# A graph recommender on one core: session items past the table's end are read from 128 copies of its last row

## The chip, the cores and the metric

The kernel runs on one core of one Trainium2 chip. The metric is device time of one execution in microseconds (us); for the kernel before it is 3001.8 us, the median of 3 runs (3000.8 to 3002.34).

## The reference

A graph of N = 12500 items with 128 features each is smoothed twice, and 512 sessions of 50 positions are scored against all items:

```
h = acc = E                                   # (12500, 128) f32
for _ in range(2):
    h = l2norm(segment_sum(adj_val[:, None] * h[adj_col], adj_row, 12500))   # 200000 edges
    acc = acc + h
g = acc / 3
hidden = g[items]                             # items (512, 50); an index past the end reads row 12499
seq = take_along_axis(hidden, alias)          # alias (512, 50), values 0 to 49
hs = sum(seq * mask) / sum(mask)              # mask = inputs != 0
nh = tanh(concat(pos, seq) @ w1)
nh = sigmoid(nh @ glu1.T + b + hs @ glu2.T)
sess = sum((nh @ w2) * mask * seq)            # per session
scores = 12 * l2norm(sess) @ l2norm(g).T      # (512, 12500)
```

The items are drawn per column. 45 of the 50 columns have an upper end near 100000 and 5 near 12480. The table ends at 12499, so about seven draws in eight of the 45 columns lie past it, 78.8% of all gathered indices in the inputs as drawn (88 to 116 of the 128 in one gather). An index past the end is the last row, 12499.

## The kernel before, in words

Two graph layers come first (to about 2600 us). GpSimd (POOL) gathers rows of the table by indirect DMA, 128 rows of 512 bytes each; TensorE (PE) multiplies them with selection matrices that VectorE (DVE) builds, and ScalarE (ACT) copies between them. Edge blocks in the stretch between are taken from a copy of the table in SBUF. When rows are final, they are finished in quads of 512 rows (the last, number 24, has 256). In layer 2 `store_totals` (line 574), on the queue of SyncE (SP), waits for each quad's totals `hrow` and products `mrow` and stores them side by side into the DRAM table `gm_scratch`, rows of 1 KB: columns 0 to 127 the total, 128 to 255 the total times half of `w1`. The last quad is finished alone, after all others, by `finish_quads`.

The session stage follows. POOL waits once for all stores (lines 690 and 691: `g_stored` and `m_stored`), then issues 200 gathers from `gm_scratch` (line 632 holds the call): 4 batches of 128 sessions, 50 positions each, one gather a position, partition p reading the 1 KB row of its own session's item. Even batches land in `arena`, odd ones in `gnat`; batch b+2 may overwrite batch b only when `seq_free` says that b's sums are done (`select`, line 1747). The indices `cidx` are made on DVE during layer 2: `sessions()` (line 1337) casts and clamps the items to 0 to 12499, and `item_step` picks them by alias.

The other engines walk an order written out by hand: 13 slots t a batch, each for one quad of 4 positions (the last slot for 2). In slot t they do two stages of batch b (`glu_quad`, `add_mean`, `sigmoid_quad`, `beta_quad`, `attend`), one score tile of batch b-1 with each, and the first work on quad t of batch b+1: four transposes (`batch_quad`, line 936), four tanh (line 1183), and the masked sum (`mean_quad`, lines 1711 and 1713). Batch b+1's stages begin when its 13 quads have landed and `mean_part` (line 1721) has closed its sum. `select` in slot 8 turns b's sum into the score weights. After the last gather no more first work is left: the last batch's 15 stages, its selection and its 25 score tiles run alone. SP stores the scores, nine DMAs a batch, through four staging buffers.

Of the kernel before, what the change touches and what calls it, by code (L numbers as in the profile page):

```python
# [5 lines left out]
F32, I32, F16 = mybir.dt.float32, mybir.dt.int32, mybir.dt.float16  # L6
# [13 lines left out]
def session_graph_scores(nc, items, inputs, alias, adj_row, adj_col, adj_val, E, pos_emb,  # L20
                         w1, w2, glu1_w, glu1_b, glu2_w, scores):
    P = 128
    N, D = E.shape
# [54 lines left out]
    QB = 4  # L78
    QR = QB * P
    QUADS = -(-N // QR)  # L80
# [3 lines left out]
    NROWS = (QUADS - 1) * QR + QB_LAST * P  # L84
# [23 lines left out]

    h1_dram = nc.dram_tensor("h1_scratch", (NROWS, D), F32, kind="Internal").ap()

    gm_dram = nc.dram_tensor("gm_scratch", (NROWS, 2 * D), F32, kind="Internal").ap()

    with ExitStack() as ctx:
        def sb(name, shape, dt=F32):
# [28 lines left out]
        take = carve(arena)  # L143
# [20 lines left out]
        lane = take(1)  # L164
        minus_lane = take(1)
        plus_one = take(1)
        nwin_i, nwide_i = (take(NG, 1).bitcast(I32) for _ in range(2))
        fold = take(HALF)
        folded = take(PART * P).rearrange("p (a s) -> p a s", a=PART)
# [304 lines left out]
        def rows_of(dram, q, n):  # L474
            return dram[bass.ds(q * QR, n * P), :].rearrange("(b p) d -> p b d", p=P)
# [34 lines left out]
        def _(sp):  # L510
# [59 lines left out]
            def store_rows(q, i, n):  # L570
                sp.wait_ge(n_h, q + 1)
                sp.dma_start(rows_of(h1_dram, q, n), hrow[:, 0:n, :]).then_inc(h_stored, 16)

            def store_totals(q, i, n):
                sp.wait_ge(n_add, q + 1)
                if n == QB:
                    sp.dma_start(erow, rows_of(E, q, n)).then_inc(loaded["Erow"], 16)
                else:
                    sp.dma_start(erow[:, 0, :], E[(FB - 1) * P:FB * P, :]).then_inc(loaded["Erow"], 16)
                    sp.dma_start(erow[0:LASTB, 1, :], E[FB * P:N, :]).then_inc(loaded["Erow"], 16)  # L580
                sp.wait_ge(n_add, q + 2)
                sp.dma_start(rows_of(gm_dram, q, n)[:, :, 0:D], hrow[:, 0:n, :]).then_inc(g_stored, 16)
                sp.wait_ge(q_mrow, q + 2)
                sp.dma_start(rows_of(gm_dram, q, n)[:, :, D:2 * D], mrow[:, 0:n, :]).then_inc(m_stored, 16)

            quads_of(sp, "sp")
            reset_quads(sp)
# [41 lines left out]
        @block.gpsimd  # L629
        def _(pool):  # L630
            def gather(dst, src, index, s):
                nc.gpsimd.indirect_dma_start(dst, None, src, bass.IndirectOffsetOnAxis(ap=index, axis=0)  # L632
                                             ).then_inc(s, 16)

            def gather_group(table, j, use, parts=P, columns=Q):
                pool.wait_ge(idx_ready[j], use + 1)
                pool.sem_inc(pool_go, 1)
                for k in range(columns):
                    gather(gath[0:parts, j * Q + k, :], table, idx_ring[0:parts, j, k:k + 1], landed[j * Q + k])

            slow_groups = pool.alloc_register("pool_slow_groups")
            pool.reg_mov(slow_groups, 0)

            def slow_gathers(table):

                def slow_group(g, c, columns):
                    windows = pool.value_load(nwin_i[0:1, bass.ds(g, 1)], min_val=0, max_val=NB)
                    with pool.If(windows > 0):
                        m = pool.snap(slow_groups, min_val=0, max_val=2 * NG)
                        pool.wait_ge(sl_group, m + 1)  # L650
                        pool.sem_inc(pool_go, 1)
                        nc.gpsimd.tensor_copy(idx_flat[:, 0:columns], col[:, bass.ds(c, columns)]).then_inc(sl_idx, 1)
                        pool.wait_ge(sl_idx, m + 1)
                        pool.sem_inc(pool_go, 1)
                        for k in range(BQ):
                            x = k % columns
                            gather(gath[:, k, :], table, idx_flat[:, x:x + 1], sl_landed)
                        pool.reg_add(slow_groups, slow_groups, 1)

                most = pool.value_load(nmax_i[0:1, 0:1], min_val=0, max_val=NB)  # L660
                with pool.If(most > 0):
                    with pool.Fori(0, ALONE) as g:
                        slow_group(g, g * Q, Q)
                    with pool.Fori(0, PERIODS) as n:
                        for m in range(DIRECT):
                            slow_group(direct_group(n, m), direct_col(n, m), Q)
                        for k in range(PART):
                            slow_group(part_group(n, k), part_col(n, k), BQ)
                    slow_group(NG - 1, REST_COL, Q)

            nc.gpsimd.iota(iota_i, pattern=[[1, P]], base=0, channel_multiplier=0).then_inc(constants_made, 1)
            nc.gpsimd.memset(ident[:, :], 0.0).then_inc(constants_made, 1)
            pool.wait_ge(constants_made, 2)
            nc.gpsimd.affine_select(out=ident[:, :], in_=ident[:, :], compare_op=ALU.not_equal, fill=1.0,
                                    base=0, pattern=[[-1, P]], channel_multiplier=1).then_inc(constants_made, 1)

            for layer, table in enumerate((E, h1_dram)):
                if layer:
                    pool.wait_ge(h_stored, 16 * (QUADS + 1))
                with pool.Fori(0, NDIRECT // SETS) as i:  # L680
                    for j in range(SETS):
                        gather_group(table, j, used(layer, j) + i)
                for j in range(NDIRECT % SETS):
                    gather_group(table, j, used(layer, j) + NDIRECT // SETS)
                gather_group(table, TAIL_SET, used(layer, TAIL_SET) + NDIRECT // SETS, TP, TQ)
                pool.wait_ge(tables_ready, 1)
                pool.wait_ge(acc_done, acc_at(layer, NA))
                slow_gathers(table)

            pool.wait_ge(g_stored, 16 * (QUADS + 1))  # L690
            pool.wait_ge(m_stored, 16 * (QUADS + 1))
            for b in range(NBATCH):
                h = b % 2
                pool.wait_ge(seq_free[h], b // 2 + 1)
                for l in range(L):
                    gather(seqs[h][:, l, :, :].rearrange("p c d -> p (c d)"), gm_dram, cidx[:, b, l:l + 1],
                           got[h][l // QB])
# [534 lines left out]
        def _(dve):  # L1232
# [3 lines left out]
            def mark(ins):  # L1236
                steps[0] += 1
                ins.then_inc(vchain, 1)

            def link(ins):  # L1240
                mark(ins)
                dve.wait_ge(vchain, steps[0])
# [44 lines left out]
            def constants():  # L1287
                dve.wait_ge(constants_made, 3)
                mark(v.memset(place_f, 0.0))
                mark(v.memset(every, 1.0))  # L1290
                mark(v.memset(plus_one, 1.0))
                mark(v.memset(recs_all, 0.0))
                mark(v.tensor_tensor(fold, ident[:, 0:HALF], ident[:, HALF:P], ALU.add))
                mark(v.memset(all_ok[:, :], 1.0))
                mark(v.tensor_copy(pick16, ident[:, :]))
                link(v.tensor_tensor(lane_of, ident[:, :], iota[:, 0:P], ALU.mult))
                link(v.tensor_reduce(lane, lane_of, AX.X, ALU.add))
                mark(v.tensor_scalar(before, iota[:, 0:P], lane[:, 0:1], None, ALU.is_gt))
                mark(v.tensor_tensor(earlier_pairs, iota[:, 0:BQ].unsqueeze(2).broadcast_to([P, BQ, BQ]),
                                     iota[:, 0:BQ].unsqueeze(1).broadcast_to([P, BQ, BQ]), ALU.is_gt))  # L1300
                link(v.tensor_scalar(minus_lane, lane, -1.0, None, ALU.mult))
                dve.sem_inc(constants_made, 1)

# [33 lines left out]
            def sessions():  # L1337
                dve.wait_ge(loaded["sess"], 48)
                mark(v.memset(cidx_f, 0.0))
                mark(v.tensor_copy(item_f, item_i))  # L1340
                mark(v.tensor_copy(ali_f, ali_i))
                link(v.tensor_scalar(mask[:, :, :], inp_i, 0.0, None, ALU.not_equal))
                mark(v.tensor_reduce(cnt[:, :], mask[:, :, :], AX.X, ALU.add))
                link(v.tensor_scalar(pick, item_f, 0.0, float(N), ALU.is_lt, ALU.mult))
                mark(v.reciprocal(rcnt[:, :], cnt[:, :]))
                link(v.tensor_tensor(item_f, item_f, pick, ALU.add))
                link(v.tensor_scalar(item_f, item_f, 0.0, float(N - 1), ALU.max, ALU.min))

            def item_step(i, k, c0):
                here = item_f[:, :, bass.ds(i * CSTEPS + (k - CSTEPS), 1)].broadcast_to([P, NBATCH, L])  # L1350
# [452 lines left out]
```

## Time and profile before

| what | us |
|---|---|
| median of 3 runs | 3001.8 |
| the profiled execution | 3004.46 |
| its span | 3002.7 |
| PE, DVE, ACT, POOL busy in the span | 2578.1, 2150.5, 1654.5, 2125.8 |

The span runs from the first to the last instruction of the profiled execution; 1.8 us lie around it. PE is busy 86% of the span, but the share falls in the last eighth, where the session stage runs. A busy time is no bound by itself: what ends last in each stage has to be read from that stage's own rows.

### The profile page before, as it was taken

Reading aid. Unit: us, or ns where it says so; the run is one execution under the profiler, and the core shown is the slowest. Engines: PE = TensorE matmul, PEld = TensorE weight load, DVE = VectorE, ACT = ScalarE, POOL = GpSimd, SP = SyncE. Lnnn points to the kernel's source line nnn. Section 1 sums busy time; section 2 is a strip of 40 time slices with the busy share of each in tenths; the row PEclk is TensorE's granted clock in tenths of the full one; section 3 lists DMA queues with packets and bytes.
Section 4 is the critical chain, followed back from the end, with each engine's and each line's share of the span. In section 5 each row is a group of like instructions: output and inputs, shape, how many; then the busy total and the mean of one; then the engine's idle time right before and its main releaser. Section 6 shows DMA issues by size and latency. Waiting matters only on the chain.

```text
span 3002.7 us, 99514 instructions
## 1 busy us (share of the span) xinstructions
PE 2578.1 (86%) x36635; PEld 2153.1 (72%) x36636; DVE 2150.5 (72%) x7092; ACT 1654.5 (55%) x3611; POOL 2125.8 (71%) x2040
## 2 busy tenths in 40 slices
PE   3899999999999999995799999998999999626677
PEld 2677777777777787774688878887887888514344
DVE  6788888888888888873377768776776766525455
ACT  1355555555555555552266666675676666513444
POOL 6777777777877777773777777777776777277630
PEclk8799999999999999997699999999999999856789
DMA  7422222112112122124222223222232222199995
GB/s 139 68 50 54 50 51 54 50 50 54 49 50 53 50 53 54 50 53 122 58 65 75 65 65 82 68 72 66 65 81 64 68 71 65 52 93 95 157 151 195
DMA packets 201718, 219.80 MB, mean 73 GB/s; under 512 B 103896, under 2 KB 155186, under 8 KB 201234
## 3 DMA queue, kind: packets, MB, share of 16 engines
q0 software_dynamic: 68224, 146.21, 24.9%
q1 hardware_dynamic: 133010, 67.11, 8.0%
q8 instruction: 308, 5.05, 0.7%
q14 instruction: 176, 1.44, 0.2%
HBM read 168.30 MB, written 44.87 MB: 71 GB/s over the span
## 4 chain that ended last, share of the span: by engine, by line
PE 53%; DVE 14%; POOL 9%; issue 9%; ACT 8%; DMA 4%; DVEq 1%; another core or an unknown queue 0%; SPq 0%; ACTq 0%; POOLq 0%
PE py L735 18%; PE win L714 10%; PE win L747 8%; POOL arena L632 7%; PE py L747 6%; DVE stages L1383 5%; ACT arena L1051 4%; PE pt L774 3%; PE pm L724 3%; POOL gnat L632 3%; DVE arena L1361 2%; DVE temps L1425 2%; ACT stages L1045 2%; DMA gnat<-gm_scratch,cidx 2%; ACT temps L1074 1%
## 5 line engine op out<-in xcount | busy, mean ns | idle before, releaser
L632 POOL DMA_INDIRECT arena<-in_L_rec_E,idx_ring x916 | 1049.7, 1146 | 304.7 <-issue 264.1
L632 POOL DMA_INDIRECT arena<-h_scratch,idx_ring x916 | 882.9, 964 | 333.3 <-issue 312.9
L1383 DVE TENSOR_SCALAR stages<-arena,stages 128x128 f32<-128x128 f32 x2700 | 768.5, 361 | 450.7 <-PE win L747 226.4
L735 PE MATMUL py<-gnat,arena 128*32 128x128 f32 x21600 | 762.6, 280 | 86.8 <-ACT arena L1051 75.4
L735 PEld LDWEIGHTS py<-gnat,arena 128*32 128x32 f32 x21600 | 555.9, 111 | 189.3 <-ACT arena L1051 130.8
L1038 ACT ACTIVATE arena<-pm,stages 128x512 f16<-128x512 f32 (+1 forms) x756 | 485.1, 642 | 233.7 <-PE pm L724 202.7
L747 PE MATMUL win<-stages 128*128 128x128 f32 x3600 | 550.7, 295 | 47.7 <-DVE stages L1383 46.6
L1045 ACT COPY stages<-py 128x512 f32<-128x512 f32 (+1 forms) x756 | 408.4, 540 | 286.9 <-PE py L735 222.6
L747 PEld LDWEIGHTS win<-stages 128*128 128x128 f32 x3600 | 453.8, 196 | 150.2 <-issue 126.2
L1361 DVE TENSOR_SCALAR arena<-arena 128x128 f32<-128x128 f32 x1840 | 499.1, 362 | 74.2 <-PE win L714 46.9
L1051 ACT ACTIVATE arena<-arena,stages 128x512 f32<-128x512 f16 (+1 forms) x756 | 513.2, 679 | 0.1
L714 PE MATMUL win<-arena 128*128 128x128 f32 (+1 forms) x3088 | 431.6, 292 | 78.0 <-DMA arena<-h_scratch,idx_ring 33.8
L714 PEld LDWEIGHTS win<-arena 128*128 128x128 f32 (+1 forms) x3088 | 391.2, 202 | 102.8 <-issue 49.5
L1031 ACT COPY idx_ring<-arena 128x8 int32<-128x8 int32 (+1 forms) x230 | 45.0, 197 | 539.1 <-PE win L714 461.0
L724 PE MATMUL pm<-bcol,stages 128*128 128x128 f16 (+1 forms) x2700 | 280.7, 223 | 0.0
L747 PE MATMUL py<-stages 128*128 128x128 f32 x1800 | 267.4, 289 | 0.0
L747 PEld LDWEIGHTS py<-stages 128*128 128x128 f32 x1800 | 219.8, 191 | 49.9 <-issue 36.4
L724 PEld LDWEIGHTS pm<-bcol,stages 128*128 128x128 f16 x2700 | 212.5, 100 | 24.5 <-issue 14.3
L632 POOL DMA_INDIRECT arena<-gm_scratch,cidx x100 | 95.9, 959 | 81.5 <-DMA gm_scratch<-temps 51.3
L632 POOL DMA_INDIRECT gnat<-gm_scratch,cidx x100 | 96.4, 964 | 43.9 <-issue 30.2
L774 PE MATMUL pt<-temps,small 128*64 128x128 f32 x1296 | 109.2, 317 | 9.1 <-DVE small L1449 9.1
L1447 DVE TENSOR_TENSOR temps<-arena,eslot 128x512 f32<-128x512 f32 x162 | 110.7, 683 | 6.4 <-PE pt L774 6.4
(218 smaller groups left out, 2225.7 us busy)
## 6 DMA issues: line engine op xcount, KB each, us to landing
scores<-stages SPq DMA_DIRECT2D x24, 768.0 KB, 21.8
arena<-in_L_rec_E,idx_ring POOLq DMA_INDIRECT x916
arena<-h_scratch,idx_ring POOLq DMA_INDIRECT x916
gm_scratch<-temps SPq DMA_DIRECT2D x48, 256.0 KB
h_scratch<-temps SPq DMA_DIRECT2D x24, 256.0 KB
small<-in_L_rec_E SPq DMA_DIRECT2D x24, 256.0 KB
scores<-arena SPq DMA_DIRECT2D x8, 768.0 KB, 3.7
arena<-gm_scratch,cidx POOLq DMA_INDIRECT x100, 15.6
```

The source lines that it names most:

```text
L632: nc.gpsimd.indirect_dma_start(dst, None, src, bass.IndirectOffsetOnAxis(ap=index, axis=0)).then_inc(s, 16)
L714: last = mm(banks[bank], gath[0:parts, s, :], sel[0:parts, s, :], start=k == 0, stop=k == columns - 1)
L724: last = mm(bcol_ps[:, c * P:(c + 1) * P], pick16[:, b:b + 1].broadcast_to([P, P]), bcol[:, bass.ds(i * P, P)], start=True, stop=True)
L735: last = mm(brow_ps[at, c * D:(c + 1) * D], oh[:, c * P + j * TILE:c * P + (j + 1) * TILE], gnat_b[:, min(b % CH * LANES + j, BLK - 1), :] ...
L747: last = mm(banks[PART_BANK[u // PU]], brows[:, u % 2, c * D:(c + 1) * D], bsel[:, u % 2, c, :], start=b % CH == 0, stop=b % CH == CH - 1)
L774: last = mm(halves_ps[half:half + HALF, a, :], recs[:, e % 2, c, :], slot_hot[:, e % 2, c, :], start=part + c < 2, stop=part + c >= BQ - 2 ...
L1038: nc.scalar.activation(dist[:, 0:n], bcol_ps[:, 0:n], ACT.Abs, bias=minus_lane).then_inc(dist_done, 1)
L1045: nc.scalar.copy(brows[:, u % 2, 0:n], brow_ps[:, 0:n]).then_inc(brow_ready, 1)
L1051: nc.scalar.activation(oh[:, 0:n], dist[:, 0:n], ACT.Relu, bias=plus_one[:, 0:1], scale=-1.0).then_inc(oh_ready, 1)
L1361: v.tensor_scalar(sel[:, j * Q + k, :], iota[:, 0:W], rowrel[:, bass.ds(c + k, 1)], val[:, bass.ds(c + k, 1)], ALU.is_equal, ALU.mult).the ...
L1383: v.tensor_scalar(bsel[:, u % 2, c, :], iota, brow[:, at], bval[:, at], ALU.is_equal, ALU.mult).then_inc(bsel_ready, 1)
L1447: v.tensor_tensor(slot_hot[:, k, :, :], iota.unsqueeze(1).broadcast_to([P, PIECE, P]), eslot[:, es].unsqueeze(2).broadcast_to([P, PIECE, P ...
```

## The change

The DRAM table `gm_scratch` gets 128 more rows, 12544 to 12671. After the last quad's totals are stored, SP issues one more DMA that writes row 12499's total, from the one partition that holds it, 128 times into the left halves of these rows; after the store of the products another for the right halves. POOL's waits before the gathers count one more DMA on each semaphore. On DVE a column `copy_of` holds lane + 44, and `sessions()` makes an index past the end 12500 + 44 + partition, so that each partition's lookups past the end go to a row of its own. `copy_of` moves the few tiles carved after it by 4 bytes.

```
-    gm_dram = nc.dram_tensor("gm_scratch", (NROWS, 2 * D), F32, kind="Internal").ap()
+    gm_dram = nc.dram_tensor("gm_scratch", (NROWS + P, 2 * D), F32, kind="Internal").ap()
...
+        copy_of = take(1)
...
+            def store_copies(half, rows, s):
+                row = rows[(N - 1) % P:(N - 1) % P + 1, (N - 1) // P % QB, :]
+                sp.dma_start(gm_dram[NROWS:NROWS + P, half * D:(half + 1) * D].rearrange("(o r) d -> o r d", o=1),
+                             row.unsqueeze(1).broadcast_to([1, P, D])).then_inc(s, 16)
...
                 sp.dma_start(rows_of(gm_dram, q, n)[:, :, 0:D], hrow[:, 0:n, :]).then_inc(g_stored, 16)
+                if n < QB:
+                    store_copies(0, hrow, g_stored)
                 sp.wait_ge(q_mrow, q + 2)
                 sp.dma_start(rows_of(gm_dram, q, n)[:, :, D:2 * D], mrow[:, 0:n, :]).then_inc(m_stored, 16)
+                if n < QB:
+                    store_copies(1, mrow, m_stored)
...
-            pool.wait_ge(g_stored, 16 * (QUADS + 1))
-            pool.wait_ge(m_stored, 16 * (QUADS + 1))
+            pool.wait_ge(g_stored, 16 * (QUADS + 2))
+            pool.wait_ge(m_stored, 16 * (QUADS + 2))
...
+                mark(v.tensor_scalar(copy_of, lane, float(NROWS - N), None, ALU.add))
...
-                link(v.tensor_scalar(item_f, item_f, 0.0, float(N - 1), ALU.max, ALU.min))
+                link(v.tensor_scalar(pick, item_f, float(N), copy_of[:, 0:1], ALU.is_ge, ALU.mult))
+                link(v.tensor_scalar(item_f, item_f, 0.0, float(N), ALU.max, ALU.min))
+                link(v.tensor_tensor(item_f, item_f, pick, ALU.add))
```

## Rows read from the trace of the kernel before

**Rows 1.** The page's 40 slices of the span (75 us each), in tenths.
```profile
PEclk8799999999999999997699999999999999856789
DMA  7422222112112122124222223222232222199995
GB/s 139 68 50 54 50 51 54 50 50 54 49 50 53 50 53 54 50 53 122 58 65 75 65 65 82 68 72 66 65 81 64 68 71 65 52 93 95 157 151 195
```
**Rows 2.** Chain that ended last, 2500 to 3003 us, its shares by line.
```profile
by line: POOL gnat L632 16.2%; POOL arena L632 15.4%; issue 12.8%; DMA gnat<-gm_scratch,cidx 9.5%; DMA arena<-gm_scratch,cidx 7.1%; PE py L735 5.6%; PE win L747 2.9%; PE win L714 2.5%; PE py L945 2.4%; another core or an unknown queue 2.4%;
```
**Rows 3.** Stretches: length, busy PE, PEld, DVE, ACT, POOL, PE clock, DMA share, GB/s.
```profile
1400.00:1425.00 25.00, 12.91 (x34) 8.46 (x34) 4.74 (x19) 0.39 (x2) 18.91 (x21) 0.50 1.05 291
...
2650.00:2700.00 50.00, 11.86 (x39) 7.25 (x38) 10.10 (x36) 10.29 (x36) 38.05 (x40) 0.50 0.94 92
...
2950.00:3003.00 53.00, 43.76 (x231) 24.55 (x228) 30.32 (x84) 23.43 (x43) 0.00 (x0) 0.98 0.53 213
```
**Rows 4.** Waits from 2620 to 3003 us: total, times, longest.
```profile
DVE small L1711 <- DMA arena<-gm_scratch,cidx: 91.7, 23, 6.9
...
DVE small L1711 <- DMA gnat<-gm_scratch,cidx: 56.3, 20, 6.6
...
POOL gnat L632 <- DVEq L1749: 13.8, 1, 13.8
```
**Rows 5.** Instructions that touch gm_scratch: ns min/median/max, first and last start.
```profile
L632 POOL DMA_INDIRECT arena<-gm_scratch,cidx x100: 942/949/1112, 2623.7 to 2812.3; - x100
L632 POOL DMA_INDIRECT gnat<-gm_scratch,cidx x100: 942/949/1110, 2686.8 to 2889.1; - x100
...
DMA to landing us min/median/max: 3.4/19.9/52.6
```
**Rows 6.** DMA queues, 2640 to 2690 us: packets, MB, share of 16 engines' time.
```profile
q0 software_dynamic: 1691, 4.62, 92.5%
```
**Rows 7.** DMA queues, 500 to 600 us (layer 1: gathers on q0).
```profile
q0 software_dynamic: 2159, 4.44, 17.6%
q1 hardware_dynamic: 1056, 0.52, 1.8%
```
**Rows 8.** DMA queues, 2750 to 2850 us (gathers on q0, score stores on q1).
```profile
q0 software_dynamic: 2966, 8.10, 86.3%
q1 hardware_dynamic: 1075, 5.76, 13.9%
```
**Rows 9.** Timeline where layer 2 ends: start, us, engine, line, [idle before, releaser].
```profile
2614.12 0.37 SPq L579 DMA_DIRECT2D small<-in_L_rec_E  x1
2614.54 0.48 SPq L580 DMA_DIRECT2D small<-in_L_rec_E  x1
...
2621.08 0.39 SPq L584 DMA_DIRECT2D gm_scratch<-temps  x1
...
2623.74 0.95 POOL L632 DMA_INDIRECT arena<-gm_scratch,cidx  x1 [51.34 <-DMA gm_scratch<-temps]
```
**Rows 10.** Timeline of the session stage.
```profile
2631.51 0.48 DVE L1713 TENSOR_SCALAR small<-arena,mask 128x128 f32<-128x128 f32 x2 [9.12 <-DMA arena<-gm_scratch,cidx]
...
2699.76 0.61 DVE L1711 SCALAR_TENSOR_TENSOR small<-arena,mask,small 128x128 f32<-128x128 f32 x2 [1.98 <-DMA arena<-gm_scratch,cidx]
...
2750.24 0.95 POOL L632 DMA_INDIRECT arena<-gm_scratch,cidx  x1 [0.30 <-issue]
...
2771.16 0.61 DVE L1711 SCALAR_TENSOR_TENSOR small<-gnat,mask,small 128x128 f32<-128x128 f32 x2 [0.93 <-DMA gnat<-gm_scratch,cidx]
...
2776.58 1.10 PE L945 MATMUL py<-gnat,gluT 128*128 128x512 f32 x2 [1.26 <-DVE gnat L1731]
...
2826.26 0.29 DVE L1747 TENSOR_TENSOR small<-small 128x128 f32<-128x128 f32 x1
...
2862.23 0.38 PE L978 MATMUL win<-accT,selT 128*128 128x512 f16 x1
...
2867.47 0.38 PE L978 MATMUL win<-accT,selT 128*128 128x512 f16 x1
...
2938.59 0.29 DVE L1721 TENSOR_TENSOR small<-small 128x128 f32<-128x128 f32 x1
```
**Rows 11.** Groups on DVE, 1449 to 1700 us: busy us, mean ns.
```profile
L1347 DVE TENSOR_SCALAR temps<-temps 128x200 f32<-128x200 f32 x1 | 0.3, 264 | 0.0
```

## The prediction, made before the change was built

> **What bounds the kernel now.** I read the page's slices first [rows 1]. In the two layers the DMA engines are about two tenths busy. In the last six slices, from 2550 us on, they go to nine tenths, while the bytes moved stay at 93 and 95 GB/s in the first of them. The same engines move 291 GB/s at full share between 1400 and 1425 us, where the table is read in order, and 213 GB/s at half share in the last 53 us, where only scores are stored [rows 3]. So in the session stage they are full of something that is slow per byte. The chain that ended last names it: in the last 500 us it runs over POOL's gathers (16.2 + 15.4%), their issue gaps and the landing of the two gather targets (9.5 + 7.1%) [rows 2]. The chain divides this between POOL and DMA in a way that can mislead, so the waits decide. DVE's masked sums waited 91.7 and 56.3 us for landings, and POOL waited only once, 13.8 us, for a buffer [rows 4]. TensorE is idle so much that its granted clock is 0.50 from 2650 to 2700 us [rows 3], the lower of its two levels.
>
> Two rates in that stage have to be told apart. POOL issues one gather every 1.265 us: 100 of them from 2623.74 to 2750.24 [rows 9, 10]. They land more slowly: the first quad is used at 2631.51, the last two gathers of the batch at 2699.76 [rows 10], 46 gathers later, 68.25 / 46 = 1.48 us each. The landing lags more and more: from 3.4 us after issue at best to 52.6 at worst [rows 5]. Thus landing, not issue, bounds the stage: DMA share 0.94 with no store beside it [rows 3].
>
> Why is a gather slow? Price a kilobyte in engine time (16 engines). Session gathers: 92.5% of 16 x 50 us is 740 us for 4.62 MB, 160 ns per kB [rows 6]. Layer gathers go by the same queue, also at random rows, in pieces half as long: 17.6% of 1600 us is 281.6 us for 4.44 MB, 63 ns per kB [rows 7]. The same engines, the same issuer, random addresses; what differs is that about 101 of the 128 rows are one and the same kilobyte. I take that for the cause. No row shows it directly, which is why it gets a rival.
>
> **The change, part by part.**
>
> Gathers. Each partition's out-of-range row is now its own. A gather carries 131 kB. At 63 ns per kB it costs 131 x 63 / 16 = 0.52 us of all engines; at 160 ns, 1.31 us, near the 1.48 us seen. The bounds: below, the in-order reads at full share, 291 GB/s [rows 3], or 0.45 us; above, no change, 1.48 us. I take 0.52, the price of the nearest operation, a gather of scattered rows. The score stores run beside the gathers of the third and fourth batch: 13.9% of 1600 us for 5.76 MB is 39 ns per kB [rows 8], so 6.4 MB of scores per batch cost 15.4 us. A batch of gathers and one of stores then need 26 + 15 = 41 us of the engines, under the 63.3 us (50 x 1.265) in which POOL issues the batch. POOL's issue becomes the bound; it does so for any price below (63.3 - 15.4) x 16 / 6.55 MB = 117 ns per kB.
>
> The Trainium skill, "Advanced Engine Details and Errata", section "Clock Domains", gives 42 to 43 ns for an unobstructed 1 KiB descriptor. By it a gather would be an estimated 0.34 us, the bound is still POOL's issue and the sum stays; this trace's 160 ns are far from it, so these reads are obstructed.
>
> Start of the gathers. POOL's two waits now include the copy stores. The left-half copies are issued in SP's idle time before the products are ready and land beside them. The right-half copies are issued behind the last product store, which starts at 2621.08. Two DMAs without a wait between them start 0.42 us apart (2614.12, 2614.54) [rows 9], so the gathers start at least 0.42 us later. Above: if one DMA engine carries all 128 pieces of 512 bytes, at 1.8% of 1600 us over 1056 packets = 27 ns each [rows 7] that is 3.5 us more, 3.9 in all. Reading all of them from one partition has no row; it lies inside the same bound as far as the rows go. I take 1.5 us. Nothing is queued behind these DMAs on SP but the score stores, over 100 us later.
>
> The Trainium skill, "DMA: Bandwidth & Descriptors", says in "Rules for kernel authors" that a short outermost dimension confines a DMA to that many engines, which speaks against a destination written as 1 x 128 rows; its section "Why a DMA increments its semaphore by 16 and not by 1" counts the slowest dimension that is not of size 1, here 128, hence 16 engines. By the one the copies cost 3.9 us, by the other about 0.6. No row here shows which.
>
> DVE. Two more operations of 128x200 in `sessions()` (0.26 us by its neighbour [rows 11]) and one on a single column: under 1 us, in layer 2 beside TensorE's work. Bounds 0 and +1 us (TensorE is the busier engine there, so a gain is excluded); I take 0.
>
> The buffer wait of 13.8 us. `seq_free` of the second batch is given at slot 8. It came late because slot 8 waited for landings: batch 1 was complete at 2771.16, its `select` at 2826.26 [rows 10], 55 us later. Now the compute of a batch decides when slot 8 is reached. From complete landing to the first stage behind the mean takes 5.4 us (2771.16 to 2776.58), a slot of two stages, two tiles and one first quad 5.24 us at the higher clock (2862.23 to 2867.47) [rows 10]. 5.4 + 7.5 x 5.24 + about 4 us for the end of the attention is 49 us behind the landing, while POOL needs the buffer at about 60. The wait goes, with 11 us to spare. Slots 8 to 12 hold only selection, ten tiles and transposes, so the engines are level with the gathers again by slot 12.
>
> The sum, against the profiled execution. First issue 2623.74 + 1.5 = 2625.2. The 200th is issued 199 x 1.265 = 251.7 us later, at 2876.9. Landing takes at least 3.4 us today [rows 5]; with 0.8 us less on the engines some 3 us remain, then DVE's last piece 0.65 us (the step from 2771.16 to its end, [rows 10]): the last mean starts at 2880.6 instead of 2938.59. From there to the end nothing is gathered: 3002.7 - 2938.6 = 64.1 us today, with TensorE at 0.98 of its clock and DMA half idle [rows 3], so I carry it over. Span 2944.7, that is 58.0 us less. The profiled execution (3004.46) lies 2.7 us above the median of the runs; taken from the median, 3001.8 - 58 = 2944.
>
> **Rivals.**
>
> (a) The forecast, POOL's issue bounds: 2944.
>
> (b) DMA still bounds. The copies lie within 128 KB; if the memory serves that stretch through few paths, they crowd as one row does, only less. Against it: at 291 GB/s a table read in order is not crowded. At 138 ns per kB, halfway between 117 and 160, a gather takes 1.13 us; two batches with stores take 57 + 15 = 72 us instead of 63: 2 x 9 = 18 us, 2962. The far end is no gain.
>
> (c) The single row isn't the cause; 1 KB rows are slow by themselves, or the change doesn't reach the gathers. For it: no gather of 1 KB rows from spread addresses is in the trace. Against it: pieces twice as long should be cheaper per byte, not 2.5 times dearer. Time 3001.8 + 1.5 = 3003.3.
>
> (d) Compute becomes the bound between the batches. 5.24 us a slot is already above the 5.06 us of four issues, and the clock was 0.50 in the waits [rows 3]. If low-clock stretches make a slot 6.7 us, a batch takes 5.4 + 7.5 x 6.7 + 4 + some 8 us for slots 8 to 12 = 68, 4 to 5 us over POOL's, three times: 2958. Against it: denser work than today keeps the clock higher than today.
>
> (e) Slower. 101 reads of one kilobyte may be served from an open place in memory, 128 different rows not. It decides above 160 ns per kB. At 180 the gathers' part of the stage (200 x 1.31 us = 262 us) grows by an eighth, 33 us: 3035. Against it stand the layer's random rows at 63 ns.
>
> **How the numbers follow.** (a) 0.71, (b) 0.08, (c) 0.07, (d) 0.10, (e) 0.04. Within (a) the start (-1 to +2.4 us), the pitch (1.25 to 1.30 us, -3 to +7) and the landing make 2936 to 2956. Reaching into (b) and (d) the range is 2934 to 2968, which leaves out the far half of (b), (c) and (e), with some of (a), under 0.2. This kernel's measurement tells 0.2% (6 us) from no change: faster by more than that 0.88 ((a), (d) and nearly all of (b)), within it 0.08, slower 0.04.
>
> **What would show it.** In the profile after: q0's price from 2640 to 2690 us falls from 160 to about 63 ns per kB, and the DMA share from 0.94 to about 0.42; quads are used every 5.06 us; no wait of POOL for `seq_free`; POOL's first gather starts between 0.4 and 3.9 us later; from the last mean to the end 64 us. The prediction is wrong if the pitch of landings stays near 1.48 us, (c) or (b); if DVE and TensorE no longer wait for the gathers but for each other, (d); or if the last 64 us themselves change.

## The result, and the profile after

The kernel after takes 2948.37 us (median of 4 runs, 2944.99 to 2950.83), the kernel before 3001.49 us beside it (4 runs). The ratio is 0.9822 with a 95% interval of 0.9805 to 0.9839: 53 us less. The forecast was 2944, in a range of 2934 to 2968. The profiled execution took 2947.89 us, its span is 2946.1; the forecast for that span was 2944.7.

The page's slices of the kernel after, to be laid against [rows 1]:

```profile
PEclk8799999999999999998599999999999999966788
DMA  7422112122112112121523222222222222223564
GB/s 141 67 52 55 50 51 53 51 51 54 50 50 53 50 50 53 49 52 47 137 55 79 72 65 75 66 69 73 73 68 72 61 76 71 64 62 105 168 213 185
```

In the last slices the DMA engines are busy three to six tenths of the time instead of nine, and move more: 168 and 213 GB/s where it was 157 and 151. The chain that ended last, from 2500 us to the end, summed by line (against [rows 2]):

```profile
by line: POOL arena L642 21.5%; POOL gnat L642 20.8%; issue 16.4%; PE py L745 6.1%; PE win L757 3.2%; PE py L955 3.1%; PE win L724 2.8%; PE py L757 2.1%; PE win L988 2.0%; PE win L990 1.9%; PE win L989 1.9%; ACT arena L1061 1.5%; ACT temps 
```

The two entries "DMA ... <-gm_scratch" no longer stand among the costly ones, and POOL's gathers together with the entry "issue" have grown from 44.4% to 58.7%: the chain now runs from issue to issue. Stretches of the kernel after (length, busy PE, PEld, DVE, ACT, POOL, PE clock, DMA share, GB/s), against [rows 3]:

```profile
2650.00:2700.00 50.00, 19.78 (x67) 12.19 (x67) 16.14 (x54) 12.42 (x41) 37.81 (x41) 0.55 0.38 105
2900.00:2946.00 46.00, 37.58 (x194) 20.24 (x193) 25.51 (x69) 20.51 (x38) 0.00 (x0) 0.98 0.57 230
```

Its instructions that touch `gm_scratch` (ns min/median/max, first and last start, then POOL's idle time by what ended it), against [rows 5]:

```profile
L642 POOL DMA_INDIRECT arena<-gm_scratch,cidx x100: 942/946/1086, 2624.7 to 2813.1; - x100
L642 POOL DMA_INDIRECT gnat<-gm_scratch,cidx x100: 942/946/1085, 2687.3 to 2876.9; - x100
...
L577 SPq DMA_DIRECT2D gm_scratch<-temps x2: 547/626/704, 2616.7 to 2619.9; - x2
its engine sat idle before it (us, times) until:
  issue: 60.6, 199
  DMA gm_scratch<-temps: 54.0, 1
...
DMA to landing us min/median/max: 2.6/2.8/4.8
```

POOL no longer waits for a buffer: of its 200 idle gaps 199 are issue, 0.30 us each, and one is the wait for the table. A gather lands 2.8 us after its issue, where it was 19.9, with 4.8 at worst for 52.6. The 16 engines spend 37.4% of 800 us on 5.25 MB, 57 ns per kB, where it was 160 [rows 6]. DMA queue from 2640 to 2690 us (packets, MB, share):

```profile
q0 software_dynamic: 1920, 5.25, 37.4%
```

The timeline of the kernel after where layer 2 ends, against [rows 9]:

```profile
2616.22 0.42 SPq L588 DMA_DIRECT2D gm_scratch<-temps  x1
2616.69 0.70 SPq L577 DMA_DIRECT2D gm_scratch<-temps  x1
2619.47 0.41 SPq L592 DMA_DIRECT2D gm_scratch<-temps  x1
2619.92 0.55 SPq L577 DMA_DIRECT2D gm_scratch<-temps  x1
2624.72 0.95 POOL L642 DMA_INDIRECT arena<-gm_scratch,cidx  x1 [54.02 <-DMA gm_scratch<-temps]
```

From the last product store to the first gather it is 5.25 us, against 2.66 before: the copies cost 2.59 us. The DMA slices from 2616 to 2624 us show where the time goes (0.2 us each: share in tenths, GB/s):

```profile
DMA  0000019920247667666532893146676576551000
GB/s 0 0 0 0 0 33 297 269 56 0 26 28 36 28 26 31 26 26 26 26 21 31 269 287 100 15 33 31 26 31 26 23 31 26 26 28 21 13 0 0
```

The block stores pass at 269 to 297 GB/s. Behind each, the copies run for about twelve slices, 2.4 us, at about 27 GB/s, while some six tenths of the 16 engines count as busy; 64 KB at 27 GB/s is 2.4 us. One engine alone would show as 0.06, so about ten are at work at a time, and together they move no more than this. That the one partition they read from is the limit is a reading: no run took the copies from several partitions. The Trainium skill, "DMA: Bandwidth & Descriptors", section "Where 436 GB/s comes from", counts 16 SBUF ports of 256 bits at 850 MHz. From this an estimate for one port is 27.2 GB/s; the trace's 27 GB/s agrees with it if the one partition is read through one port.

The session stage of the kernel after, against [rows 10]:

```profile
2631.21 0.48 DVE L1726 TENSOR_SCALAR small<-arena,mask 128x128 f32<-128x128 f32 x2 [10.43 <-DMA arena<-gm_scratch,cidx]
...
2688.85 0.62 DVE L1724 SCALAR_TENSOR_TENSOR small<-arena,mask,small 128x128 f32<-128x128 f32 x2 [1.35 <-DMA arena<-gm_scratch,cidx]
...
2752.82 0.62 DVE L1724 SCALAR_TENSOR_TENSOR small<-gnat,mask,small 128x128 f32<-128x128 f32 x2 [1.86 <-DMA gnat<-gm_scratch,cidx]
...
2796.48 0.29 DVE L1760 TENSOR_TENSOR small<-small 128x128 f32<-128x128 f32 x1
...
2881.22 0.29 DVE L1734 TENSOR_TENSOR small<-small 128x128 f32<-128x128 f32 x1
```

The first batch now takes 57.6 us from first quad to last (before 68.25), which is 46 gathers at 1.25 us. Batch 1 is complete at 2752.82 and its `select` runs at 2796.48, 44 us later (before 55), some 17 us ahead of POOL's need: the first gather of the fourth batch is issued at about 2814 us. The last mean starts at 2881.22, 57.4 us earlier than before. From there to the end it is 64.9 us, before 64.1.

How near the compute is behind POOL's issue, the four transposes that open a slot show. All belong to batch 2, whose quads are taken up in the slots of batch 1:

```profile
2777.31 0.60 PE L946 MATMUL pt<-ident,arena 128*128 128x128 f32 x4
2782.55 0.60 PE L946 MATMUL pt<-ident,arena 128*128 128x128 f32 x4
...
2795.33 1.11 PE L946 MATMUL pt<-ident,arena 128*128 128x128 f32 x4 [4.27 <-DMA arena<-gm_scratch,cidx]
...
2808.33 1.11 PE L946 MATMUL pt<-ident,arena 128*128 128x128 f32 x4 [3.64 <-DMA arena<-gm_scratch,cidx]
2813.58 1.12 PE L946 MATMUL pt<-ident,arena 128*128 128x128 f32 x4 [2.85 <-DMA arena<-gm_scratch,cidx]
```

A slot takes 5.24 us, as the prediction read from the kernel before, and four issues take only about 5.0. The engines fall behind by some 0.2 us a slot and catch up in the shorter slots that follow. From 2795.33 on TensorE waits for landings again, 4.27, 3.64 and 2.85 us, some 11 us in all. So issue ends last in this batch, and the compute has that much to spare.

The added DVE operations, two of the three new or changed lines in `sessions()` (busy us, mean ns, idle us; the third is the old clamp with another bound):

```profile
L1358 DVE TENSOR_SCALAR temps<-temps,stages 128x200 f32<-128x200 f32 x1 | 0.4, 358 | 0.0
...
L1360 DVE TENSOR_TENSOR temps<-temps 128x200 f32<-128x200 f32 x1 | 0.4, 369 | 0.0
```

Together they are 0.7 us of DVE, in layer 2. What they do to the end of layer 2 can't be read to a microsecond: over the profiles of all kernels here the last product store is issued between 2617.5 and 2623.2 us, 2621.08 before and 2619.47 after. Much of the spread between single runs comes from there.

### The profile page after: what moved, and what is told of

Its sections match the earlier page's. It is cut to its first block, busy times and chain, and to the rows that moved or that the text cites. A ratio compares the mean times of both kernels' runs of the same rounds, so it can differ in the third digit from the quotient of the medians.

```text
span 2946.1 us, 99519 instructions
## 1 busy us (share of the span) xinstructions
PE 2563.1 (87%) x36635; PEld 2142.1 (73%) x36636; DVE 2153.5 (73%) x7095; ACT 1653.0 (56%) x3611; POOL 2116.8 (72%) x2040
## 4 chain that ended last, share of the span: by engine, by line
PE 54%; DVE 14%; POOL 11%; issue 10%; ACT 8%; DVEq 1%; DMA 1%; SPq 0%; ACTq 0%; POOLq 0%
PE py L745 18%; PE win L724 10%; PE win L757 8%; POOL arena L642 8%; PE py L757 7%; DVE stages L1396 5%; ACT arena L1061 4%; PE pt L784 3%; POOL gnat L642 3%; PE pm L734 3%; DVE arena L1374 3%; DVE temps L1438 2%; ACT stages L1055 2%; ACT temps L1084 1%; PE py L724 1%
```

## The experiments

In this table "price" is engine time per kB of gather from 2640 to 2690 us (share x 800 us / MB), "landing" the median and the longest time from issue to landing, "stage" the time from the first gather to the last mean. The first two rows rest on four executions each, the last two on five, all others on one. A single time carries the spread of the layers and of the last piece behind the last mean: nine executions of the kernel before on one chip lie between 2999.98 and 3008.34 us. The stage is the better measure.

| kernel | us | price, ns per kB | landing, us | stage, us |
|---|---|---|---|---|
| before | 3001.5 | 160 | 19.9, 52.6 | 314.9 |
| after (128 copies) | 2948.4 | 57 | 2.8, 4.8 | 256.5 |
| e1 table rows, no copies (other items are scored) | 2947.3 | 54 | 2.8, 5.1 | 259.2 |
| e2 one copy read | 3007.0 | 169 | 20.1, 52.2 | 313.8 |
| e12 three quarters on one copy | 2960.0 | 60 | 4.1, 20.3 | 270.6 |
| e5 two copies read | 2947.5 | 55 | 3.1, 6.5 | 259.3 |
| e3 four copies read | 2946.2 | 54 | 2.9, 5.3 | 258.6 |
| e4 sixteen copies read | 2952.2 | 54 | 2.8, 4.8 | 257.8 |
| e7 extra loads | 2951.0 | 51 | 3.4, 5.6 | 258.2 |
| e8 tiny memset on POOL | 2943.9 | 55 | 2.8, 5.0 | 256.5 |
| e9 the same in the kernel before | 3001.8 | 162 | 19.8, 52.4 | 314.4 |
| e11 longer memset on POOL | 3012.1 | 55 | 2.8, 4.6 | 322.2 |
| e6 four copies stored (5 runs) | 2943.7 | 57 | 2.9, 5.8 | 259.0 |
| e10 after again (5 runs) | 2947.5 | 55 | 2.8, 4.9 | 257.2 |

**Is it the one shared address?** Two theories: A, the reads of one row crowd; B, something else in the change helped (the added region, the waits, the later start). This and the following cuts of code are written short; they name only the line that differs from the change.

```
 e2: copy_of = lane * 0 + (NROWS - N)              # everything else as in the change
 e1: copy_of = -97 * lane - 1; no store_copies, waits as before
```

> All of the change is kept (128 copies stored, the longer waits, the added DVE operations), only the added number is the same for all partitions, so that every lookup past the end reads the first copy. The output is unchanged. Theory A (one shared address): 160 ns per kB again, landings every 1.48 us, a wait of POOL for a buffer of some 14 us; 3001.5 + 2.6 us for the copy stores = 3004 us. Theory B (what helped is something else in the change, such as the gathers no longer touching the block just stored, the larger table or the later start): near 2948 us.

> No copies are stored and no wait is added; an index past the end becomes row 12499 - 97 * partition of the table itself, so each partition still reads one row of its own again and again, but rows that lie 97 KB apart and are there anyway. It changes what is computed: those items are other items. Theory A (it is the one shared address that made the gathers slow): the gathers cost about 57 ns per kB of engine time as with the copies, POOL's issue bounds the session stage, and the first gather starts 2.6 us earlier than with the copies because the copy stores are gone; 2945 us. Theory B (it is something about the copies' compact 128 KB, or about the added stores and waits): the price goes back towards 160 ns per kB and the time towards 3000 us.

Kernel e2, DMA queue from 2640 to 2690 us, and POOL's wait for a buffer from its `gm_scratch` instructions:

```profile
q0 software_dynamic: 1741, 4.75, 100.5%
```
```profile
  DVEq L1762: 11.1, 1
```

e2 kept all of the change but the distinct addresses and lost all of the gain: 169 ns per kB, a stage of 313.8 us, the buffer wait back, and 3007 us. The time is 3 us over the expected 3004; the piece behind the last mean took 67.2 us instead of 64.1. e1 has no copies at all and the full gain; its rows lie 97 KB apart, so it doesn't matter either that the copies lie close together:

```profile
q0 software_dynamic: 1899, 5.16, 35.0%
```

Its first gather starts 2.6 us after the last product store, as before the change, which prices the copy stores a second time. The time itself, 2947.3 instead of 2945, doesn't show these 2.6 us; one run can't. Theory B is out: with everything else kept, the one address alone brings the old price back.

**How many rows are needed?** The added number is `(lane & 3) + 44`, and so on for 16 and 2.

```
+ copy_of = int(lane) & (k - 1); copy_of += NROWS - N        # k = 4, 16, 2
```

> As the change, but partition p reads copy p mod 4: four rows take all lookups past the end, each shared by 32 partitions on all 16 engines. Output unchanged. If one row serves at most about one kilobyte in 13 ns (101 of 128 rows in 1.31 us), four rows serve four times as much and no longer bound: 57 to 65 ns per kB, below the 117 ns at which landing and POOL's issue are equal, 2948 us. If rows that lie side by side are served by one place in memory (crowding by neighbourhood, not by address), four adjacent kilobytes still crowd: 120 to 160 ns per kB and 2960 to 3004 us.

> As the change, but partition p reads copy p mod 16: sixteen rows, each shared by 8 partitions. Output unchanged. Crowding by address: 57 ns per kB, 2948 us, the same as 128 copies. Crowding by neighbourhood: between the run with four rows and the change.

> As the change, but partition p reads copy p mod 2: two rows take all lookups past the end. Output unchanged. Four rows gave 54 ns per kB, no crowding left; one row 169. If a row serves its readers one after another, 101 reads in 1.31 us or 13 ns each, two rows serve two reads in that time and the 12.4 ns between reads at POOL's pace (101 per 1.25 us) leave each half idle: 55 to 75 ns per kB, POOL's issue bounds, 2944 to 2950 us. If crowding comes from the number of engines that meet at one row (16 at one, 8 at each of two), it halves: about 110 ns per kB, still below the 117 where landing falls behind, so the time alone doesn't tell; the price per kB does.

Kernel e5, the gathers' queue from 2640 to 2690 us, then beside the score stores, from 2750 to 2850 us, e5 first and the change (128 rows) second:

```profile
q0 software_dynamic: 1917, 5.25, 35.9%
...
q0 software_dynamic: 3706, 10.13, 41.8%
...
q0 software_dynamic: 3744, 10.23, 35.4%
```

With no stores beside them, four, sixteen and even two rows are as good as 128: 54 to 55 ns per kB. Beside the stores 128 rows still cost 55 ns, but two cost 41.8% x 1600 / 10.13 = 66 ns: some crowding is left, well below the 117 where it would cost time. Crowding by neighbourhood is out, since the rows are adjacent. e4's 2952 us stands beside a stage of 257.8 us; its layers ended late (2622.2). The second idea for two rows had the price at about 110 ns if 8 engines meet at each row. No row shows which engine serves which partition, so with partition p mod 2 as many as 16 may meet at both, and the run doesn't decide on engines per row. It agrees with a row that serves its readers at a limited rate, one row being just too slow.

**Is it a rate?** Put about 76 of the 101 reads on one row.

```
+ copy_of = (lane > 95.5) * lane; copy_of += NROWS - N
```

> As the change, but the partitions 0 to 95 all read copy 0 and only 96 to 127 their own: about 76 of the 101 reads past the end meet at one row. Output unchanged. If one row serves its reads one after another at about 13 ns per kilobyte, 76 take 0.99 us of the 1.25 us between two gathers: below the limit, so landing keeps up, POOL's issue bounds and the time is 2944 to 2952 us, with the price between the uncrowded 55 and 117 ns per kB. If it isn't a rate but a cost of each read that shares a row, three quarters of the extra cost stay: 55 + 0.75 x 110 = 138 ns per kB, above 117, landing falls behind and the time is 2960 to 2975 us.

Kernel e12, the gathers' queue from 2640 to 2690, then from 2750 to 2800 and from 2800 to 2850 us, each with the stores' queue where there is one:

```profile
q0 software_dynamic: 1907, 5.22, 39.0%
...
q0 software_dynamic: 1751, 4.81, 67.2%
q1 hardware_dynamic: 839, 4.57, 22.0%
...
q0 software_dynamic: 1766, 4.82, 82.3%
q1 hardware_dynamic: 797, 3.69, 17.8%
```

Neither expectation holds for the whole run. Alone, in the first batch, the gathers keep up (60 ns per kB), as the rate says and the cost per shared read doesn't. Beside the score stores the price climbs to 67.2% x 800 / 4.81 = 112 and then 137 ns, where 128 rows stay at 55. Landing falls behind by up to 20 us and the run ends at 2960, so the rate had this part wrong, and there the numbers are those of the second idea (138 ns, 2960 to 2975). The number I had used, 13 ns per read, was taken from gathers alone. In the kernel before, 4.62 MB in 50 us are 35.2 gathers, 1.42 us for 101 crowded reads, 14 ns each [rows 6]; beside stores it was 8.10 MB in 100 us, 61.8 gathers, 1.62 us, 16 ns each [rows 8]. 76 reads at 16 ns are 1.22 us, nearly the pitch of 1.25: little margin. But e12 itself needs more than that. 4.81 MB in 50 us are 36.7 gathers, 1.36 us each, and put on its 76 crowded reads alone this is 18 ns. If the other reads of a gather take their turn as well, at 3.6 ns each (57 ns per kB over 16 engines), the figures meet: 15.4 ns for a crowded read in e12 and 15.1 in the kernel before, beside stores. This is an estimate fitted after the run, and no run tests it. A crowded row at roughly 13 to 16 ns per kilobyte is what the runs bear out; what in the memory sets it stays open.

**What bounds the stage now?** A: POOL's issue. B: DMA work in part. D: compute between the batches.

```
 e7: + 28 loads of 512 KB, E -> temps, two in flight, on SP after finish_quads
 e8, e9: + nc.gpsimd.memset(bcol[0:1, n:n + 1], 0.0)  ahead of each session gather
 e11:    + nc.gpsimd.memset(bcol[:, 0:256], 0.0).then_inc(pool_slow, 1); pool.wait_ge(pool_slow, ...)
```

> The change, with 28 loads of 512 KB from the item table into a buffer that nobody reads any more, issued by SP right after the last store of layer 2, two in flight, beside the first batch's gathers (14.7 MB; some 50 to 60 us, before SP's first score store is due). Output unchanged. Theory A (POOL's issue bounds the stage, the DMA engines have 60% to spare): the DMA share of 2640 to 2690 us rises from 0.37 to 0.8 or more, each landing comes about 1 us later, but the last mean still starts near 2881 us; 2946 to 2951 us. Theory B (DMA work still sets the pace in part): the gathers' landings spread to well over 5.0 us a quad and the end moves by a good part of the added engine time, 2960 us or more.

Kernel e7, the stretch from 2640 to 2690 us:

```profile
2640.00:2690.00 50.00, 11.15 (x40) 7.16 (x40) 11.39 (x40) 10.65 (x38) 38.12 (x40) 0.50 1.12 308
```

With the DMA engines full (1.12) and 308 GB/s moving, landings came 0.6 us later in the median and the stage grew by 1.7 us, to 258.2, within what it varies between the kernels without crowding and without added loads (256.5 to 259.3). B is out for the first batch, where the loads ran. The 2951 us are again a late end of the layers.

> The change, with one tiny memset on POOL ahead of each of the 200 session gathers (one element of a tile that is free by then); the pitch of POOL's issue grows by some 0.1 to 0.3 us, d, to be read from its trace. Output unchanged. Theory A (POOL's issue is the bound): the time grows by 199 x d, all of it, 20 to 60 us. Theory D (compute between the batches is the bound): the slack takes part of it, less than half is seen.

> The kernel before, with the same memset ahead of each session gather. Output unchanged. Theory A (landing of the crowded gathers bounded the stage before, at 1.48 to 1.7 us a gather): a pitch of 1.25 + d hides behind the landings while it stays below them, and less crowding in flight even helps; the time grows by 0 to 10 us for d up to 0.2. If POOL's issue had been the bound before as well, by 199 x d.

Kernel e8, POOL's timeline (start, length, idle before):

```profile
2640.36 0.09 POOL L706 MEMSET bcol<- 1x1 f16 x1
2640.67 0.95 POOL L642 DMA_INDIRECT arena<-gm_scratch,cidx  x1 [0.22 <-issue]
2641.62 0.09 POOL L706 MEMSET bcol<- 1x1 f16 x1
2641.92 0.95 POOL L642 DMA_INDIRECT arena<-gm_scratch,cidx  x1 [0.21 <-issue]
```

Both missed their aim: the memset (0.09 us) vanished in the 0.30 us between two gathers and the pitch stayed at 1.25, so d was zero and nothing could be told apart. The longer one, with a wait for its end, was the mended test:

> The change, with a memset of 128 x 256 on POOL ahead of each session gather, and POOL waiting for its end before it issues the gather, so that it can't disappear in the 0.30 us that the sequencer takes between two gathers (the tiny memset of the run before did: 0.09 us each, pitch unchanged at 1.25 to 1.27 us). Output unchanged. The pitch grows by d, to be read from the trace, some 0.2 to 0.8 us. Theory A (POOL's issue bounds the stage): the span from the first gather to the last mean grows from 256.5 us by 199 x d, all of it. Theory D (compute is as near a bound): the first 0.1 us or so of d per gather are taken up by slack, and clearly less than 199 x d is seen.

Kernel e11, its gathers, and the last mean on DVE's timeline:

```profile
L643 POOL DMA_INDIRECT arena<-gm_scratch,cidx x100: 951/951/1090, 2624.9 to 2863.8; - x100
L643 POOL DMA_INDIRECT gnat<-gm_scratch,cidx x100: 951/952/1114, 2703.1 to 2943.6; - x100
```
```profile
2947.09 0.29 DVE L1737 TENSOR_TENSOR small<-small 128x128 f32<-128x128 f32 x1
```

The pitch is (2943.6 - 2624.9) / 199 = 1.601 us, against 1.267: d = 0.334, 199 x d = 66.5 us. The stage grew from 256.5 to 322.2, 65.7 us. All but 0.8 us of it is seen, and 0.8 us is inside what the stage varies: POOL's issue is the bound and compute has hardly a part in it. D is out. How far off it is, the waits for landings above tell: 11 us over 50 gathers. By this estimate, an issue faster by more than about 0.2 us a gather would meet the compute.

**Cheaper copies.** Since four rows do, store only four.

```
-  gm_dram = ... (NROWS + P, 2 * D)      +  (NROWS + 4, 2 * D)
-  broadcast_to([1, P, D])               +  broadcast_to([1, 4, D])
+  copy_of = (int(lane) & 3) + (NROWS - N)
```

> The change with only 4 rows added, written by two DMAs of 4 pieces instead of 128, and copy p mod 4 read (three small DVE operations more). Output unchanged. In the profile of the change the first gather starts 5.25 us after the last product store is issued, before it was 2.66: the copies' 64 KB leave one partition at 27 GB/s, 2.4 us. With 2 KB they take almost nothing: the first gather 2.8 to 3.2 us after that store, all else as with four rows of 128: 2.0 to 2.4 us faster than the change itself, 2944 to 2946 us against 2947 to 2949. If the wait for one more DMA costs what it does whatever its size, the two are alike.

> The change itself, unaltered, beside the version with four rows on the same chip, to give the two a common measure: 2948 us, and the ratio to the kernel before 0.982.

Kernel e6, the end of layer 2:

```profile
2620.38 0.40 SPq L592 DMA_DIRECT2D gm_scratch<-temps  x1
2620.83 0.66 SPq L577 DMA_DIRECT2D gm_scratch<-temps  x1
2623.37 0.95 POOL L642 DMA_INDIRECT arena<-gm_scratch,cidx  x1 [51.88 <-DMA gm_scratch<-temps]
```

3.0 us from the product store to the first gather, where the change has 5.25: 2.3 us less, inside the 2.0 to 2.4 expected. The median is 2943.71 us against 2947.49 for the change on the same chip; the ratios to the kernel before are 0.9798 (0.9784 to 0.9811) and 0.9811 (0.9798 to 0.9825). The intervals overlap, so the trace shows the gain of the start and the times only lean the same way.

## Why the prediction was right, point by point

The cause, the next bound and the time came out as forecast; the size of one term did not, and some of the closeness is luck.

- **The cause.** The price of 160 against 63 ns per kB, put down to the one shared row: shown, by e2 (address alone undone, all of the gain lost) and e1 (no copies, only the addresses spread, all of it there). "Crowds as one row does, only less" for neighbouring copies, rival (b), is out: 128, 16, 4 and 2 adjacent rows cost 54 to 57 ns with no stores beside them. What makes one row slow, the memory's own reason, stays open.
- **Gathers.** Forecast 63 ns per kB, DMA share 0.42; measured 57 and 0.37. It was taken from the nearest operation, which has pieces half as long; that may be why it was a little dear. One reading ahead of it was off: nine tenths of the DMA engines stand in four slices from 2627 us on, not in six from 2550; nothing in the sum hangs on it.
- **POOL's issue as the next bound**, every 1.265 us: measured 1.267, and shown by e11, with e7 against a bound by DMA work.
- **Start of the gathers.** Forecast +1.5 us with bounds 0.42 and 3.9; measured 2.59 from the last product store. This is the term that was mis-sized. I weighed one engine against sixteen, and took the source in one partition to lie inside that bound; about ten engines were busy at a time, and moved only 27 GB/s together, most likely for that one partition. The Trainium skill, "DMA: Bandwidth & Descriptors", section "Why a DMA increments its semaphore by 16 and not by 1", gives sixteen engines by the dimension of 128; the busy share of about 0.6 agrees with many engines and not with one. The 0.6 us that I drew from it were wrong all the same. The forecast lay between the two figures, and that it missed by only 1.1 us is luck.
- **DVE.** 0.26 us each was forecast, 0.36 and 0.37 measured, hidden as forecast as far as the spread of the layers allows one to say.
- **The buffer wait** went, as forecast; `select` came 44 us behind the landing, not 49.
- **The last mean** was forecast at 2880.6, measured 2881.22. This closeness is partly luck: the late start (+1.1 us) was masked by layers that ended 1.6 us earlier, and pitch and landing added about 1.1.
- **The last 64 us** were 64.9. Between the runs here this piece varies from 61.7 (e5) to 67.2 us (e2), which the forecast's own range had left out.
- **Rival (d)** was ready to be believed on 5.24 against 5.06 us a slot; the slots did take 5.24 us, but each batch caught up in its later slots, as the prediction had it, and e11 leaves at most about 1 us to it. **(c)** and **(e)** fall with the price per kB.
- The median was 4 us over the forecast, the profiled span only 1.4. The difference is in the offset I subtracted: the profiled execution before lay 2.7 us over its median, the one after 0.5 us under.

## What to carry to other kernels

When DMA engines are full and the bytes per second are low, price a kilobyte in engine time and lay it beside another operation of the same queue; if it is two or three times dearer, ask how many of the addresses are the same. Indices that are clamped to one row make such a place; a handful of copies is enough (here four; two still crowd a little beside stores, at 66 ns per kB against 55). It should be a handful, because 64 KB of copies read from one partition went at 27 GB/s and delayed the start by 2.6 us. Behind the stall removed stood the issue of the gathers themselves, 1.25 us each, readable ahead of time from the first and the last start of a hundred of them.

## What the runs showed of the hardware that was not expected

- One kilobyte of DRAM that is read again and again while the 16 DMA engines are busy nine tenths or more served one read in about 14 ns, some 16 beside stores (e12: 18, or 15 if the other reads count). Two rows already show no crowding alone (55 ns of engine time per kB, against 160 to 169) and little beside stores (66). Three quarters of the load on one row are harmless alone (60) and not beside stores (112 to 137).
- A 0.09 us memset between two indirect DMAs on POOL costs nothing: the 0.30 us gap takes it in.
- A DMA whose source is one partition moved 27 GB/s with six tenths of the engines' time taken: another place where the busy share is high and the bytes are few.
